# A merged stage with more of the shared expert in its steps, in another order

### Which function is being tuned?

```python
x = _layernorm(x + _L0_xattn_ref(x, ctx_1024, ctx_1024, fside_BxSxS2_0, ...), axis=-1)
x = _layernorm(x + _L0_ffn_ref(x, ...), axis=-1)

def _L0_ffn_ref(hidden_states, gate_w, w_gate, w_up, w_down, ws_gate, ws_up, ws_down):
    ...
    scores = jax.nn.softmax(x @ gate_w, axis=-1)
    topk_w, topk_idx = jax.lax.top_k(scores, K)          # K = 2 of E = 8
    ...
    for e in range(E):
        hid = jax.nn.silu(x @ w_gate[e]) * (x @ w_up[e])
        y = y + w_per_expert[:, e:e + 1] * (hid @ w_down[e])
    shared = jax.nn.silu(x @ ws_gate) * (x @ ws_up) @ ws_down
    return (y + shared).reshape(b, s, h)
```

### Which lines change?

SH1, the number of shared blocks ahead of the tiles, goes from 10 to 11, so 5 are left behind them. Units start in step 2 (LEAD 2) and seven of them (LED 7) sit in the steps. In a step the projection comes ahead of the logit, then the unit's hidden part; the down parts of two units come together in every second step. The first expert weights (of the shared expert) are loaded in two halves in step 1 in place of before step 0, and the router's tables are made in step 0 and no longer ahead of it. The router's shares join the step of the starts.

```diff
--- before.py
+++ after.py
@@ -2055,7 +2055,7 @@
 
 
 ASIDE = SHARED // 2
-SH1 = 5 * SHARED // 8
+SH1 = 11 * SHARED // 16
 
 
 NX = 10
@@ -2080,8 +2080,8 @@
         NPAIR = TT // BT
         GN = 8
         NGROUP = 2 * TT // GN
-        LEAD, LED = 6, 3
-        PICK1, PICK2, SHARE, START, PLACE, SPLIT, MARK = range(LED, LED + 7)
+        LEAD, LED = 2, 7
+        PICK1, PICK2, START, PLACE, SPLIT, MARK = range(LED, LED + 6)
         INDEX = MARK + NGROUP
         OWNER = INDEX + 1
         MAGIC = 12582912.0
@@ -2248,10 +2248,9 @@
             load_reciprocals(1)
             load_residual(1)
             sp.dma_start(den, craw_v[last, HD].rearrange("x (k n) -> x k n", n=P)).then_inc(den_in, 16)
-            sp.dma_start(raw[:], A["L0_ffn_gate_w"].rearrange("(k p) n -> p k n", p=P)).then_inc(g_in, 16)
             sp.wait_ge(ob_done, 1)
             load_residual(2)
-            sp.dma_start(w[:, 0], scr["ws"][NE * P:(NE + 1) * P]).then_inc(shared_in, 16)
+            sp.dma_start(raw[:], A["L0_ffn_gate_w"].rearrange("(k p) n -> p k n", p=P)).then_inc(g_in, 16)
             for c in range(NCH):
                 if c == 1:
                     sp.wait_ge(recip_lo, 1)
@@ -2263,6 +2262,9 @@
                     load_reciprocals(c + 2)
                 if c + 2 < NCH:
                     load_rows(c + 2)
+                if c == 1:
+                    for part in range(2):
+                        sp.dma_start(w[:, 0, part], scr["ws"][NE * P:(NE + 1) * P, part]).then_inc(shared_in, 16)
                 if c + 3 < NCH:
                     load_residual(c + 3)
             sp.wait_ge(projected, NT * NCH)
@@ -2433,6 +2435,8 @@
 
             def project(c):
 
+                if c > LEAD + 1:
+                    pe.wait_ge(acc_done, BT * ((c - LEAD) // 2) + BT)
                 pe.wait_ge(cnb_done, KH * c + KH)
                 for tt in range(NT):
                     if NT * c + tt >= BT:
@@ -2572,22 +2576,25 @@
             spread(0)
             pe.wait_ge(ob_done, 1)
             for c in range(NCH + 2):
+                if c < NCH:
+                    project(c)
                 if c >= 2:
                     logit(c - 2)
-                if c < NCH:
-                    project(c)
+                for u in unit_of(c):
+                    pe.wait_ge(shared_in, 32)
+                    hidden_unit(u)
                 if c >= 2:
                     logit_turn(c - 2)
                 if c + 1 < NCH:
                     spread(c + 1)
                 for u in unit_of(c):
-                    pe.wait_ge(shared_in, 16)
-                    hidden_unit(u)
+                    if u % 2:
+                        pe.wait_ge(res_done, NT * min(c + 1, NCH))
+                        down_unit(u - 1)
+                        down_unit(u)
                 if 1 <= c <= NCH:
                     turn_rows(c - 1)
-                for u in unit_of(c):
-                    if u:
-                        down_unit(u - 1)
+            pe.wait_ge(res_done, NT * NCH)
             for u in range(LED, FIRST):
                 if u == START:
                     count()
@@ -2720,14 +2727,14 @@
             act.sem_inc(gated_done, 2)
             upper_rows(0)
             for c in range(NCH + 2):
+                if 1 <= c <= NCH:
+                    normalise_rows(c - 1)
                 if c >= 2:
                     copy_logits(c - 2)
-                if 1 <= c <= NCH:
-                    normalise_rows(c - 1)
+                for u in unit_of(c):
+                    gate(u, u % 2)
                 if c + 1 < NCH:
                     upper_rows(c + 1)
-                for u in unit_of(c):
-                    gate(u, u % 2)
                 if 1 <= c <= NCH:
                     take_rows(c - 1)
             act.wait_ge(less_top, 1)
@@ -2991,6 +2998,18 @@
                     dve.wait_ge(x_out[1], 16)
                 accumulate(BT * c, c, early if c < ASIDE else acc)
 
+            def tables_of_router():
+
+                dve.wait_ge(g_in, 16)
+                dve.tensor_copy(wa[:], raw[:]).then_inc(wa_done, 1)
+                dve.memset(plain[:], 1.0).then_inc(plain_set, 1)
+                dve.wait_ge(wa_done, 1)
+                dve.tensor_tensor(wb[:], raw[:], wa[:].bitcast(F32), ALU.subtract).then_inc(w_done, 1)
+                dve.wait_ge(plain_set, 1)
+                dve.wait_ge(tables, 8)
+                dve.tensor_copy(upperF[:], upper[:]).then_inc(cast_done, 1)
+                dve.tensor_copy(onesF[:], ones[:]).then_inc(cast_done, 1)
+
             dve.memset(rs.bitcast(F32), 0.0).then_inc(rs_zero, 1)
             dve.memset(sel[:].bitcast(F32), 0.0).then_inc(sel_set, 1)
             dve.wait_ge(sel_made, 5)
@@ -3002,19 +3021,12 @@
             dve.tensor_copy(oa, oraw).then_inc(oa_done, 1)
             dve.wait_ge(oa_done, 1)
             dve.tensor_tensor(ob, oraw, oa.bitcast(F32), ALU.subtract).then_inc(ob_done, 1)
-            dve.wait_ge(g_in, 16)
-            dve.tensor_copy(wa[:], raw[:]).then_inc(wa_done, 1)
-            dve.memset(plain[:], 1.0).then_inc(plain_set, 1)
-            dve.wait_ge(wa_done, 1)
-            dve.tensor_tensor(wb[:], raw[:], wa[:].bitcast(F32), ALU.subtract).then_inc(w_done, 1)
-            dve.wait_ge(plain_set, 1)
-            dve.wait_ge(tables, 8)
-            dve.tensor_copy(upperF[:], upper[:]).then_inc(cast_done, 1)
-            dve.tensor_copy(onesF[:], ones[:]).then_inc(cast_done, 1)
             for c in range(NCH + 2):
                 if c < NCH:
                     for tt in range(NT):
                         add(c, tt)
+                for u in unit_of(c):
+                    shared_hidden(u, u % 2)
                 if c >= 2:
                     take_logits(c - 2)
                 if c + 1 < NCH:
@@ -3023,13 +3035,12 @@
                     spreads(c)
                 if c == 0:
                     reciprocals()
+                    tables_of_router()
                 for u in unit_of(c):
-                    shared_hidden(u, u % 2)
+                    if u % 2:
+                        join_block(u // 2)
                 if 1 <= c <= NCH:
                     take_rows(c - 1)
-                for u in unit_of(c):
-                    if u and u % 2 == 0:
-                        join_block(u // 2 - 1)
             scores()
             for u in range(LED, FIRST):
                 shared_hidden(u, u % 2)
@@ -3039,9 +3050,8 @@
                     first_choice()
                 if u == PICK2:
                     second_choice()
-                if u == SHARE:
+                if u == START:
                     shares()
-                if u == START:
                     starts()
                 if u == PLACE:
                     places()
```

### Where does the old version spend its time?

How to read it: one execution, slowest core, us unless ns; L and a number is a source line. 1 busy time by engine, 2 the same in 40 slices (tenths; PEclk the granted TensorE clock), 3 DMA queues, 4 the chain that set the end, 5 groups by cost and what they waited for, 6 DMA issues and landing times. The chain is left out here.

```text
span 3021.7 us, 42695 instructions
## 1 busy us (share of the span) xinstructions
PE 2759.4 (91%) x14144; PEld 1779.3 (59%) x14145; DVE 2034.4 (67%) x3033; ACT 1419.2 (47%) x2556; POOL 985.4 (33%) x1002
## 2 busy tenths in 40 slices
PE   7989999999999889999998999867999679999995
PEld 6754455555545345555555555446666469888895
DVE  5568877777777388887887888544665557333337
ACT  2315666666666634444443554433444343333334
POOL 4467530000000044343345555453000350334322
PEclk9979999999999999999999999978999789999998
DMA  6989985353633155555555453345665433323425
GB/s 225 315 243 272 247 225 82 50 77 49 79 48 46 35 121 144 158 160 154 148 152 155 125 140 102 103 131 97 110 113 97 129 102 113 135 87 104 176 84 165
DMA packets 246190, 400.00 MB, mean 132 GB/s; under 512 B 37712, under 2 KB 147896, under 8 KB 244728
## 3 DMA queue, kind: packets, MB, share of 16 engines
q1 hardware_dynamic: 177940, 251.20, 31.4%
q10 hardware_dynamic: 49299, 82.70, 12.9%
q0 software_dynamic: 18768, 63.79, 6.9%
HBM read 231.46 MB, written 166.14 MB: 132 GB/s over the span
## 5 line engine op out<-in xcount | busy, mean ns | idle before, releaser
L655 DVE TENSOR_REDUCE an_m<-an_psm 128x1 f32<-128x1024 f32 x512 | 604.2, 1219 | 161.8 <-PE an_psm L579 161.0
L635 ACT ACTIVATE an_probs<-an_pst 128x512 f32<-128x512 f32 x1024 | 533.7, 604 | 305.9 <-PE an_pst L606 304.5
L1408 ACT ACTIVATE wj_probs<-wj_pst 128x512 f32<-128x512 f32 x512 | 297.7, 595 | 349.0 <-PE wj_pst L1250 339.5
L1125 POOL TENSOR_TENSOR wj_sums<-wj_sums,wj_probs 128x512 f32<-128x512 f32 x192 | 266.8, 1390 | 316.6 <-ACT wj_probs L1408 313.3
L1439 DVE TENSOR_REDUCE wj_m<-wj_pm 128x1 f32<-128x512 f32 x512 | 323.8, 679 | 17.5 <-PE wj_pm L1225 17.2
L579 PE MATMUL an_psm<-an_ks,an_qs 127*128 127x512 f32 x768 | 262.8, 423 | 6.4 <-DVE an_m L655 6.4
L606 PE MATMUL an_pst<-an_qs,an_ks 128*128 128x512 f32 x768 | 252.2, 407 | 3.3 <-ACT an_probs L635 3.3
L1239 PE MATMUL wj_pacc<-wj_probs,wj_vs 128*64 128x512 f32 x1024 | 250.3, 610 | 2.7 <-ACT wj_probs L1408 2.7
L579 PEld LDWEIGHTS an_psm<-an_ks,an_qs 127*128 127x128 f32 x768 | 129.8, 189 | 177.3 <-issue 142.3
L591 PE MATMUL an_pacc<-an_probs,an_vs 128*32 128x512 f32 x1536 | 204.6, 604 | 9.1 <-ACT an_probs L635 8.2
L1250 PE MATMUL wj_pst<-wj_qs,wj_ks 128*128 128x512 f32 x512 | 203.7, 398 | 0.0
(11 more groups left out here) (431 smaller groups left out, 5923.8 us busy)
## 6 DMA issues: line engine op xcount, KB each, us to landing
ew_w<-scr_ws SPq DMA_DIRECT2D x10, 3072.0 KB, 12.0
scr_ws<-wide_pair POOLq DMA_DIRECT2D x27, 1024.0 KB, 5.7
an_qs<-scr_q SPq DMA_DIRECT2D x48, 256.0 KB, 11.8
an_ks<-scr_k SPq DMA_DIRECT2D x48, 256.0 KB, 13.4
ac_qs<-scr_xq ACTq DMA_DIRECT2D x48, 256.0 KB, 5.5
wj_qs<-scr_mq ACTq DMA_DIRECT2D x18, 512.0 KB, 5.1
wj_ks<-scr_mk ACTq DMA_DIRECT2D x18, 512.0 KB, 6.1
scr_xs<-x_acc SPq DMA_DIRECT2D x2, 4128.0 KB, 16.5
```

The lines of the kernel that those rows point to most:

```text
L635: act.activation(probs[:, s % 2, j], pst[:, (GH * s + j) % RING], ACT.Exp, scale=HD ** -0.5).then_inc(exp_done, 1)
L655: dve.tensor_reduce(m1[:, hq, col:col + 1], psm[:, n % 2], AX.XY, ALU.max).then_inc(mx_done, 1)
L1125: eng.tensor_tensor(sums[:, x % CPB, j], earlier, probs[:, s % RING, j], ALU.add).then_inc(sum_done[j], 1)
L1408: act.activation(probs[:, x % RING, j], pst[:, j], ACT.Exp, scale=BHD ** -0.5).then_inc(exp_done, 1)
```

### What were the times without the change?

| what | value |
|---|---|
| median of the runs | 3033.43 us |
| the profiled execution's own time | 3023.5 us |
| its span | 3021.7 us |
| merged stage, logits included | about 2370 to 2491 us of the span |
| units of the routing | about 2491 to 2578 us |
| tiles | about 2578 to 2936 us |
| blocks behind the tiles, and the end | about 2936 to 3022 us |
| granted TensorE clock, 2420 to 2445 us | 0.77 |
| granted TensorE clock, 2500 to 2550 us | 1.00 |

### What did the forecast say?

No engine was full in the merged steps, where TensorE ran a dependent chain; at the end VectorE was busier. Plus 5, minus 8.6, plus 2.5, minus 1.5 gave minus 2.6 us: 3030 us, range 3019 to 3039.

### Faster or slower?

The edit cost 0.8% of the run time.

The changed kernel took 3061.69 us (median of 4 runs, 3060.97 to 3068.58) against 3029.30 us for the kernel before beside it (median of 4): a ratio of 1.008, 95% interval 1.0045 to 1.0115. The ratio on record is not the quotient of these two medians, which differ by 32.4 us (1.0107, inside the interval). It is slower by more than the noise.

What follows compares the result with a forecast made beforehand.

Steps and rivals of the forecast that it cites:

- Step 0 gives back the wait for VectorE: Merged stage, step 0: VectorE, freed of the router tables, gives back 3.8 us.
- Halved weights that land late: Merged stage: weights loaded in halves may arrive late and cost 2 of the 5 us by which the stage ends later.
- A step takes 13 us in place of 11.0: Merged stage, steps 2 to 5: estimated 13 us a step, as the spread of the next reciprocals comes behind the half block.
- the stage was to end 5 us later: Merged stage: should end 5 us later, range 3 to 8.
- Its half block was priced at 4.3 us: Merged steps: one half block takes 4.3 us of TensorE.
- The wait of the logit for the lower half: Merged steps: projection ahead of the logit covers TensorE's 1.8 us idle in each step for the lower half of the rows.
- The steps behind them: Merged stage, steps other than 2 to 5: little more time than before.
- The routing takes 8.6 us less: Behind the merged stage: routing runs beside 15 half blocks in place of 17, minus 8.6 us.
- 2.5 us are lost at the gather: Routing: one half block less hides the gather of the first rows, plus 2.5 us, an estimate.
- The end gains 1.5 us: Behind the tiles: one block less, worth about 9 us, against plus 7.5 us for pairs, a gain of 1.5 us.
- The two pairs more behind the last block: End: pairs combined inside blocks fall from ten to eight; 3.8 us a pair behind the last block, plus 7.5 us.
- The strongest way to slower: Merged stage: longer VectorE chain and late weights, seven steps over 14.5 us each, 15 us later, 3041 us; slower had chance 0.04.

### Why was the prediction wrong?

The prediction gave 3030 us, 3019 to 3039, and no measurable change. The kernel took 3061.69 us, 1.008 times the kernel before. The main cause is the merged stage, which took 138.1 us and not 109.8: 9.3 us of that are the late weights (with the weights loaded early alone it took 128.8), 7.5 us the new order of items (with the old order as well, 121.3; a second profile of that code has 124.4, so 4.4 to 7.5), and the rest, 11.5 us (14.6 by that second profile), came with the four half blocks put into it. Beside it, the routing and the first tiles lost 12.8 us to two waits (with both moved, 80.6 and 365.8 us in place of 86.7 and 372.5). With all of these undone, the half blocks still where the change put them, the kernel took 3038.93 us, 1.0005 times the kernel before: what the half blocks cost in the stage, they gave back behind it.

Point by point:

- Step 0 gives back the wait for VectorE, 3.8 us. Right: with the router's tables made later the wait is gone, and the projection of step 1 starts 15.3 us behind the first spread in place of 19.9.
- Halved weights that land late cost up to 2 us. This term was furthest out for its size. The term had no row behind it and left out what stands ahead of the load in its queue: the residual load of the same queue waits for the normalised rows of chunk 0. The weights were issued 26.5 us behind the first spread, TensorE waited 8.9 us for them, and the stage lost 9.3 us: with the weights loaded ahead of the steps it took 128.8 us and not 138.1.
- A step takes 13 us in place of 11.0. Too low: 15.1 us over steps 3 to 6, and this is the failed step that cost most: the stage was to end 5 us later and ended 28.3 us later, 19.0 without the late weights. The 13 us were an estimate without a sum. Its half block was priced at 4.3 us, from the last blocks of the kernel before, where the granted clock was 0.97, while steps of that kernel ran at 0.77 (2420 to 2445 us). In the changed kernel steps 3 to 6 ran at 0.87, and the projections of steps 3, 5 and 7 took 4.5 to 5.2 us and not 3.2. The wait of the logit for the lower half, 1.8 us a step, was covered as said. The chain from spread to next projection showed as waits of 1.2 to 2.0 us ahead of those three projections. Not in the estimate was that a small spread waits for VectorE, 1.4 us in each of the four steps. With the old order back these steps ran at 1.00 in 13.9 us each (at 0.98 in 14.1 in a second profile), with the same idle time in other places. Why the new order loses the clock stays open. The steps behind them, which were to take little more, took 6.0 us more.
- The routing takes 8.6 us less with two half blocks less, and 2.5 us are lost at the gather. The count of the work was right, the timing wrong: the routing took 86.7 us against 85.9. Taking out the half block between second choice and count put the count directly behind the choice; TensorE idled 4.4 us and then ran at a granted clock of 0.50 for the next 3.7 us. With the count behind its half block the routing took 80.6 us. TensorE waited only 1.3 us for the gathered rows themselves. But the tiles lost 5.4 us, by a wait that the prediction did not look for: the gathers of the first rows are paced by half blocks that are numbered from the end of the routing, one fewer of them is left, and the first scatter, in the same queue, went out 27.5 us behind the turn of the first rows, before 23.3.
- The end gains 1.5 us. Right in sign, too small: 77.8 us became 72.8. The two pairs more behind the last block cost 5.5 us and not 7.5: from the last sum of a block to the end it is 32.5 us in place of 27.0. The block itself was then worth 10.5 us and not 9.
- The strongest way to slower named the longer chain and the late weights at 15 us and 3041 us. It was the right place with half its size, and it held nothing of the 12.8 us behind the stage.

### What carries over to other kernels?

Before a load, a scatter or a count is moved or renumbered, read what its in-order queue waits for ahead of that place: it starts when that wait ends, not where its step begins. When work leaves a stage that others hide behind, list each wait that was covered or numbered by that work, and price it without the cover. A stage of many short waits is costed at the clock that such a stage has shown, not at the full one.

### What did the runs show of the hardware?

The total idle time did not settle TensorE's granted clock: with 321 matmuls and 10.4 or 10.6 us of idle time it was 0.86 or 1.00, with 5.6 us less of busy time at 1.00. Two more profiles gave 0.86 and 0.98. The windows differed in where the idle time lay; that this is the cause is argued and not shown. The part of the program ahead of the change, the same in all six profiles, ended between 2381.1 and 2408.7 us, a spread of 27.6 us, as large as the effect that was looked for; a single profiled span is no measure of such a change.

DMA: Bandwidth & Descriptors (the Trainium skill, Anatomy of one DMA — SWDGE (gpsimd) path) says that a semaphore wait of a DMA happens on the issuing sequencer, before dispatch. The trace agrees: the changed kernel's queue issued nothing for 14.6 us, from the end of the row loads at 2404.09 to the residual load at 2418.70, and the weights went out 4.5 us behind that. With the weights ahead of that wait they went out 5.2 us behind the first spread and not 26.5.
